# Projection ahead of transposes on TensorE, evictions behind decays on ScalarE, and a fifth second product per chunk on GpSimd

**Trace summary.** How to read it: one execution, slowest core, us unless ns; L and a number is a source line. 1 busy time by engine, 2 the same in 40 slices (tenths; PEclk the granted TensorE clock), 3 DMA queues, 4 the chain that set the end, 5 groups by cost and what they waited for, 6 DMA issues and landing times.

```text
span 3723.7 us, 58539 instructions; the slowest of 8 cores (3703.6 to 3723.7 us)
## 1 busy us (share of the span) xinstructions
PE 3470.1 (93%) x17412; PEld 2311.1 (62%) x17412; DVE 2771.0 (74%) x3001; ACT 2195.0 (59%) x4174; POOL 1962.8 (53%) x1605
## 2 busy tenths in 40 slices
PE   7999998999989879888779999999999999999998
PEld 6887887888878778777754444444444444444443
DVE  4989989999999999999988777777777433334342
ACT  4988878878788888888876577777761000000000
POOL 4988989989899898999961222222210000000000
PEclk8888788887987999999989999999999999999999
DMA  6868556565655666656678787888879665665651
GB/s 205 243 197 234 181 195 179 179 195 188 198 178 168 202 192 198 191 176 209 203 276 276 240 258 256 261 274 286 285 233 280 170 142 147 166 162 136 162 156 51
DMA packets 339226, 756.49 MB, mean 203 GB/s; under 512 B 187616, under 2 KB 196448, under 8 KB 293600
## 3 DMA queue, kind: packets, MB, share of 16 engines
q1 hardware_dynamic: 314448, 645.52, 57.4%
q0 software_dynamic: 24080, 106.97, 9.5%
q10 hardware_dynamic: 384, 0.26, 0.0%
HBM read 577.28 MB, written 118.75 MB: 187 GB/s over the span
## 4 chain that ended last, share of the span: by engine, by line
PE 60%; DVE 17%; issue 9%; ACT 9%; DMA 3%; POOL 2%; DVEq 0%; ACTq 0%; SPq 0%; POOLq 0%
PE pb L1651 24%; PE pb L1625 21%; PE pb L1531 8%; DVE pb L1150 8%; DVE hcb L1170 5%; ACT pb L771 5%; PE pb L1546 4%; PE pb L1513 2%; POOL ub L1384 2%; DMA wsl<-w2t 1%; DVE hcb L1150 1%; DVE bnst L1079 1%; ACT wsl L698 1%; PE pb L1506 1%; DMA bbf<-bc_s 1%
## 5 line engine op out<-in xcount | busy, mean ns | idle before, releaser
L1384 POOL TENSOR_TENSOR ub<-dxt,bbf 128x1024 f32<-128x1024 f32 x512 | 1206.8, 2389 | 65.5 <-DMA bbf<-bc_s 56.6
L1531 PE MATMUL pb<-xlt,wxt 128*128 128x256 f32 x4096 | 1020.1, 409 | 22.7 <-DVE dtb L1132 21.8
L1531 PEld LDWEIGHTS pb<-xlt,wxt 128*128 128x128 f32 x4096 | 828.9, 206 | 156.0 <-issue 33.9
L771 ACT ACTIVATE pb<-dtb,appT 128x255 f32<-128x255 f32 x2048 | 852.9, 463 | 115.3 <-DVE pb L1150 73.9
L1625 PE MATMUL pb<-w1s,xq1t 128*128 128x512 fp8e4 x4096 | 884.7, 379 | 2.2 <-ACT w1s L1000 2.2
L1651 PE MATMUL pb<-w2s,xq2t 128*128 128x512 fp8e4 x4096 | 884.2, 379 | 0.0
L1150 DVE TENSOR_TENSOR_SCAN pb<-pb,ub 128x1024 f32<-128x1024 f32 x355 | 813.8, 2292 | 54.1 <-ACT pb L771 16.4
L1546 PE MATMUL pb<-identT,hcb 128*128 128x128 f32 x4064 | 592.5, 311 | 179.5 <-DVE hcb L1170 178.8
L1625 PEld LDWEIGHTS pb<-w1s,xq1t 128*128 128x128 bf16 x4096 | 400.8, 98 | 485.0 <-issue 2.7
L1651 PEld LDWEIGHTS pb<-w2s,xq2t 128*128 128x128 bf16 x4096 | 400.8, 98 | 483.3
L1546 PEld LDWEIGHTS pb<-identT,hcb 128*128 128x128 f32 x4064 | 554.4, 162 | 217.4 <-issue 211.2
(11 more groups left out here) (109 smaller groups left out, 2659.9 us busy)
## 6 DMA issues: line engine op xcount, KB each, us to landing
wxt<-wxpt SPq DMA_DIRECT2D x128, 1024.0 KB, 7.1
wsl<-w1t SPq DMA_DIRECT2D x72, 1024.0 KB, 7.5
wsl<-w2t SPq DMA_DIRECT2D x64, 1024.0 KB, 7.6
gp<-w2t SPq DMA_DIRECT2D x128, 512.0 KB, 5.4
g_s<-gb SPq DMA_DIRECT2D x256, 256.0 KB, 4.1
gp<-g_s SPq DMA_DIRECT2D x128, 512.0 KB, 5.1
w1r<-w1t POOLq DMA_DIRECT2D x112, 512.0 KB, 5.9
tok<-x SPq DMA_DIRECT2D x32, 1024.0 KB, 8.7
```

What stands on the lines that cost most here:

```text
L771: e.activation(out=a_ps[g % 2][:, n * TC + 1:(n + 1) * TC], in_=dtb[k % 3][:, 1:TC], func=AF.Exp, scale=app[:, dh * NST + s:dh * NST + s + ...
L1384: e.tensor_mul(ub[:, at_:at_ + 4 * TC].rearrange("p (n t) -> p n t", n=4), dxt[k % 2].unsqueeze(1).to_broadcast([128, 4, TC]), bbf[:, j * ...
L1531: mm = e.matmul(x_ps, wxt[k % 2][:, dc * 128:(dc + 1) * 128], xlt[c % 2][:, dc * TC:(dc + 1) * TC], start=(dc == 0), stop=(dc == ND - 1))
```

**Starting point.**

- timed runs: 3696.58, 3835.83, 4019.95 us (median 3835.83)
- profiled execution, its own time: 3725.19 us
- span of the slowest core in it: 3723.7 us (all cores 3703.6 to 3723.7)
- scan stage / FFN in this span: until about 1930 us / the rest
- busy in the span: PE 3470.1, DVE 2771.0, ACT 2195.0, POOL 1962.8 us
- scan, x512: 2.29 us each (VectorE)
- product with C: 1.22 us on VectorE (x355), 2.41 us on GpSimd (x157)
- input `u`, x512: 2.39 us each (GpSimd)
- matmul of the projection, x4096: 0.41 us each, overlapping

**Computes.**

```python
# x: (8, 2048, 2048); each core has one of the 8 sequences
x = x + layernorm(ssm(layernorm(x)))
x = x + layernorm(ffn(layernorm(x)))

# ssm: N = 16 states for each of 2048 channels
x_proj = einsum('bld,ed->ble', x, W_xproj)          # 2048 + 16 + 16 outputs
dt = softplus(x_proj[..., :D]); B_ssm, C_ssm = the last 32
A = -exp(A_log)
h = exp(dt_t * A) * h + dt_t * B_t * x_t            # scan over the 2048 tokens
y_t = einsum('bdn,bn->bd', h, C_t) + D * x_t

# ffn: two linear layers (2048 -> 8192 -> 2048), each with layernorm of its input,
# 8-bit activations, ternary weights; exact gelu between them
```

**Modification.** The list of steps in which GpSimd takes a second product has five entries per inner chunk instead of four. The pieces for the next chunk get other slots: steps 8, 9, 11 and 12 have two pieces of token transposes each, steps 10 and 13 one piece of B and C. TensorE runs the 16 matmuls of the projection in one go, then the pieces. ScalarE evicts the pieces at the end of the step, behind the decays of groups 0 and 1 of the next step. The store of B and C is issued in step 13 as before. One weight slice series in the FFN starts one unit later.

```diff
-PG2 = [(8, 9, 14)] + [(5, 8, 9, 14)] * (NCH - 2) + [(5, 9)]
+PG2 = [(8, 9, 14)] + [(5, 7, 9, 12, 14)] * (NCH - 2) + [(5, 9)]
...
         if c + 1 < NCH:
-            misc_at(k0 + 8, 1, ("x", c + 1, 0))
-            misc_at(k0 + 9, 0, ("x", c + 1, 1))
-            misc_at(k0 + 9, 1, ("x", c + 1, 2))
-            misc_at(k0 + 10, 0, ("x", c + 1, 3))
-            misc_at(k0 + 10, 1, ("bc", c + 1, 0))
-            misc_at(k0 + 11, 0, ("x", c + 1, 4))
-            misc_at(k0 + 11, 1, ("x", c + 1, 5))
-            misc_at(k0 + 12, 0, ("x", c + 1, 6))
-            misc_at(k0 + 12, 1, ("x", c + 1, 7))
+            for dh, slot, key in ((8, 0, 0), (8, 1, 1), (9, 0, 2), (9, 1, 3), (11, 0, 4), (11, 1, 5),
+                                  (12, 0, 6), (12, 1, 7)):
+                misc_at(k0 + dh, slot, ("x", c + 1, key))
+            misc_at(k0 + 10, 0, ("bc", c + 1, 0))
             misc_at(k0 + 13, 0, ("bc", c + 1, 1))
...
-    slice_of = {6 + 2 * i: first_of[NK] + i for i in range(16)}
+    slice_of = {7 + 2 * i: first_of[NK] + i for i in range(16)}
...
-            if (k, 0) in at_step and at_step[k, 0][0] != "bc":
-                act_evict(e, at_step[k, 0])
             if k + 1 < NK:
                 for n in range(4):
                     act_decay(e, k + 1, 0, n)
-            if (k, 1) in at_step and at_step[k, 1][0] != "bc":
-                act_evict(e, at_step[k, 1])
...
             for slot in range(2):
-                if (k, slot) in at_step and at_step[k, slot][0] == "bc":
+                if (k, slot) in at_step:
                     act_evict(e, at_step[k, slot])
-                    if slot == 0:
-                        act_bc_store(e, c + 1)
+            if dh == 13 and c + 1 < NCH:
+                act_bc_store(e, c + 1)
...
             if k + 3 < NK:
-                pe_xproj(e, k + 3, 0, 6)
-            if (k, 0) in at_step:
-                if k >= 1:
-                    e.wait_ge(s_ye, k)
-                pe_misc(e, at_step[k, 0])
-                last = misc[at_step[k, 0]] + 1
-            if k + 3 < NK:
-                pe_xproj(e, k + 3, 6, 11)
-            if (k, 1) in at_step:
-                pe_misc(e, at_step[k, 1])
-                last = misc[at_step[k, 1]] + 1
-            if k + 3 < NK:
-                pe_xproj(e, k + 3, 11, ND)
+                pe_xproj(e, k + 3, 0, ND)
+            for slot in range(2):
+                if (k, slot) in at_step:
+                    if slot == 0:
+                        e.wait_ge(s_ye, k)
+                    pe_misc(e, at_step[k, slot])
+                    last = misc[at_step[k, slot]] + 1
```

**Estimate beforehand.** VectorE and GpSimd were taken to fill each scan chunk of about 235 us together. The terms +1 - 3 + 3 - 1 gave 0 us per chunk, times seven, so 3705 us, with a range of 3665 to 3840 us.

**Effect.** The kernel after the change took 3749.4 us in the median (3745.99 to 3921.6, 4 runs), the kernel before 3766.75 us (3696.58 to 4019.95, 4 runs). On the lowest time of before, 3697 us, that is 51 us.

A forecast was written before the change was run, and what follows sets the result against it.

The forecast's parts named there:

- The term for the products, +1 us: Scan stage: a fifth second product on GpSimd, 2.36 us more there, 1.23 us less on VectorE; +1 us per chunk.
- The term for the projection, -3 us: Scan stage: with the projection first, ScalarE's softplus waits less for it in token transpose steps; -3 us per chunk.
- The term for the evictions, +3 us: Scan stage: evictions no longer hide behind projection pieces, a step takes 15.9 instead of 13.9 us; +3 us per chunk.
- The term for the freed decays, -1 us: Scan stage: decays no longer wait for a transpose, 6.3 us per chunk before; perhaps -1 us per chunk.
- The other side, slower by 8 us a chunk to 3785 us: Scan stage: evictions' round trips delay each of four transpose steps by 2 us; slower by over 2%, chance 0.08.

**Why the prediction was wrong.**

It forecast no change, 3705 us, from four terms per chunk that cancelled: +1 us for the products, -3 for the projection in one go, +3 for the evictions, -1 for the freed decays. Measured was a ratio of 1.0138, about 51 us slower. The time lay in the range (3665 to 3840 us), but the sum was wrong: at like clock a chunk grew by 8.6 us (231.4 to 240.0). The term that failed most is the one for the evictions, +3 us: in steps 8 and 9 alone the change lost 5.8 us.

Times of a chunk are here means over the profiled chunks of all 8 cores whose steps 8 to 13 ran at a granted clock of 0.92 or over, unless another clock is named.

**The main cause.** TensorE's pieces for the next chunk now come after the whole projection, so that nothing is left for TensorE to do while ScalarE evicts them. TensorE's waits for these evictions went from 0 to 15.9 us a chunk, and its idle time in steps 8 to 13 from 8.1 to 16.4 us. With the new order alone a chunk took 238.9 instead of 231.4 us, and the whole kernel 1.0187 times as long (1.0074 to 1.0299). With the new list of products alone it took 230.3 us and the kernel's ratio was 1.0 (0.9969 to 1.003). The change as a whole had 240.0 us. The order has two halves, TensorE's and ScalarE's; with ScalarE's evictions of tokens put back and TensorE's kept, a chunk still took 239.8 us. TensorE's old order with the late evictions was not run.

**How the order costs it.** Two waits carry most, and they overlap. Evictions behind the copy of the carry wait for VectorE's product, which in step 8 is late: TensorE idled 6.3 us in the middle of its two transposes. Putting only the evictions ahead of that copy brought 3.9 us a chunk back (236.1 us). Without the round trip from the first transpose through its eviction to the second, in a kernel that leaves out the first piece's tokens, it took 234.3 us, 5.7 us less. Without both it took 232.7 us: 7.3 of the 9.7 us between the change and the old order with the same products. The other 2.4 us sit in steps 9 and 13; that the pieces of B and C, met too early by ScalarE, are the cause in step 13 fits the 5.3 us of waits in the trace (1.3 before), but no run took them away alone.

These gains are read from chunks at the higher clock in one profiled execution each. The kernels as a whole don't show them: their ratios to before were 1.0127 with the evictions ahead of the copy and 1.0161 without both waits, where the change had 1.0138, and 28 and 20 of their 48 chunks ran under 0.84, where none of the change's did. At that clock the kernel without both waits needed 247.1 us a chunk and the old order with the same products 237.8, so there the two waits are not the whole of it.

**The term for the products, +1 us, is not where the loss is.** It was read from GpSimd's busy 222.6 of 235 us. In the old order a chunk with one more product took 1.1 us less, though GpSimd was busy 223.7 us of it instead of 220.5: a nearly full engine alone isn't the bound. In the new order the change's chunk took 1.1 us more than the order's alone, but by medians 239.2 and 239.1 us, so the sign there stays open.

**The term for the projection, -3 us, did not reach VectorE.** ScalarE's wait for the projection did vanish (53.8 us before, 9.6 us after, over the scan stage; at like clock 3.4 and 0.0 us a chunk), but what matters is when VectorE gets the softplus, and ScalarE now reaches it only behind two evictions and their round trip. VectorE's wait for it rose from 41.2 to 60.7 us (at like clock 2.0 and 7.8 a chunk), and GpSimd's for `a0t` from 24.7 to 77.1 us (0.1 and 10.3). No run has this term alone. It was also sized from rows at a clock of 0.82; in chunks under 0.84 ScalarE's wait was 9.0 us and VectorE's 7.0, in those at like clock there was not so much to gain. The prediction saw that eviction and softplus stand in one queue in the steps of B and C, and overlooked the same in the four steps of transposes. The Trainium skill, "PSUM — Partial Sum Buffer", section "Engine vs sequencer instructions", says that ScalarE's, VectorE's and GpSimd's queues are strictly first in, first out; the trace agrees, with `a0t` starting at 1152.75 us, directly behind the second eviction, while GpSimd waited 3.6 us for it.

**The term for the evictions, +3 us, was the right mechanism and far too small.** The round trips in a row were named. Missing was what stood ahead of the first eviction: the copy of the carry, with 3.15 us of wait for VectorE in step 8. The prediction had one step of each pair absorb its delay and the other cost 1.5 us. In the second pair, steps 11 and 12, that came out (1.5 us in all). In the first, step 8 grew by 1.5 us and step 9 by 4.3 (12.2 to 16.5): before, step 9 had made up for a long step 8, and now it couldn't. And step 13, with B and C, for which the sum had no cost, grew by 2.1 us.

**The term for the freed decays, -1 us, was not measured alone.** The wait it was to end didn't end: ScalarE's evictions waited 6.3 us for transposes before and 7.2 us after in the same stretch (3.2 and 6.8 a chunk at like clock), and what stands behind them now is `a0t` and the softplus. With the evictions put back around the decays and TensorE's order kept, a chunk took 239.8 instead of 240.0 us, but there ScalarE stood 5.4 us a step at the first of them.

**The other side, slower by 8 us a chunk to 3785 us,** had nearly the right size per chunk (8.6 us measured), though not spread over four steps as it said. From the lowest timed 3697 us its seven chunks give 3753 us, near the measured 3746 to 3750. It started from the profiled 3725 us, and so it stood for a loss of over 2%, which wasn't measured, with a chance of 8%.

**The clock.** The sum was made from steps at 0.81 of the full clock, where TensorE had no gap, and then applied to all. By the trace of before, 26 of 48 chunks ran at 0.92 and over and 20 under 0.84, 7.0 us apart. A chunk in the new order alone cost 7.5 us more at the higher and 14.2 us more at the lower clock. Why the change's profiled execution had no such chunk among its 48 stays open: the order alone had 24 of them.

**What to carry to other kernels.**

When two engines hand a single buffer back and forth, keep a piece of other work between the hand-overs on the engine that produces it; the gathered order looks tidier and leaves every hand-over bare. Before an instruction is moved back in an engine's order, look at what already stands there: it inherits the wait of the instruction ahead, and hands its own to all behind it. And compare chunks at like clock before a difference between two traces is believed: here the profiles were 21 us apart and the kernels 51.

**What the runs showed of the hardware.**

- A busier TensorE isn't a faster one: its busy time in the profiled span went down by 103 us, at a mean granted clock of 0.960 instead of 0.929, while the kernel lost 51 us.
